# Attention and mixture of experts on one core: expert ids to registers without a check, and writes of q and k ahead of the stacks

### Which function is being tuned?

```python
# x: [4, 1024, 256] f32
x = layernorm(x + attention(x))   # 16 heads of 16; row q sees every key k <= q + 64
x = layernorm(x + moe(x))

def moe(x):                       # 16 experts, 4 per token, and 2 shared ones
    scores = sigmoid(x @ router_weight.T)
    sc = scores + e_bias          # the best 2 of 4 groups by their top-2 sum, then the best 4 experts in them
    tidx = top4(masked(sc)); tw = scores[tidx] / sum(scores[tidx]) * 2.5
    y = (silu(x @ gate_w[e].T) * (x @ up_w[e].T)) @ down_w[e].T   # for every expert e
    return sum_over_tidx(tw * y) + mlp_shared(x)
```

### What was edited?

The ids are loaded to PE's registers with the option that leaves out the comparison with 0 and NE - 1 and the assert behind it. SyncE issues the writes of chunks 2, 3 and 4 ahead of the waits and reads for the stacks of round 0 and its v, in place of behind them.

```diff
             def load_experts(b, n):
                 on.wait_ge(f["unit_done"], b + 1)
                 _, regs = nc.values_load_multi_w_load_instructions(
-                    expert[b % 2][0:1, n:n + REGS], engines=[mybir.EngineType.PE], min_val=0, max_val=NE - 1)
+                    expert[b % 2][0:1, n:n + REGS], engines=[mybir.EngineType.PE], min_val=0, max_val=NE - 1,
+                    skip_runtime_bounds_check_because="the ids are counts of experts that are held to at most NE - 1")
...
             sp.dma_start(eb[:], ebias.partition_broadcast(P)).then_inc(f["w_loaded"], 16)
+            for c in range(2, 5):
+                project(c)
             for p in range(2):
                 sp.wait_ge(qk_written[p], 128)
                 sp.wait_ge(v_written[p], 16)
...
             load_v(0)
-            for c in range(2, NC - 1):
+            for c in range(5, NC - 1):
                 project(c)
             put_max(0, 0)
             project(NC - 1)
```

### Where does the old version spend its time?

The page is one execution under the profiler, slowest core; times in us unless marked ns, Lnnn a source line. Parts: engine busy times, 40 slices in busy tenths (PEclk is TensorE's granted clock), DMA queues, the critical chain, the costliest instruction groups (busy, mean ns, idle before and its releaser), DMA issues.

```text
span 1254.9 us, 24541 instructions
## 1 busy us (share of the span) xinstructions
PE 1056.3 (84%) x8451; PEld 590.1 (47%) x8451; DVE 863.1 (69%) x1833; ACT 626.5 (50%) x1409; POOL 469.5 (37%) x682
## 2 busy tenths in 40 slices
PE   7696999989777998988997779888898776998895
PEld 4353333344422555544554445454555445654463
DVE  6486787777884666788667676687567556587453
ACT  4323677766444555654555456554455463322332
POOL 7552111152156102223444633214625630286332
PEclk9897999999897999999999899999999898998998
DMA  5753257420123433234366634232636643443320
GB/s 177 214 173 109 69 198 267 125 68 26 49 89 116 62 92 76 58 71 97 98 155 113 169 75 89 61 76 79 150 94 137 181 104 70 136 121 107 90 76 21
DMA packets 181078, 136.07 MB, mean 108 GB/s; under 512 B 105152, under 2 KB 156096, under 8 KB 180960
## 3 DMA queue, kind: packets, MB, share of 16 engines
q1 hardware_dynamic: 170112, 106.17, 33.2%
q0 software_dynamic: 9216, 25.18, 6.4%
q10 hardware_dynamic: 1632, 3.15, 0.9%
HBM read 54.55 MB, written 60.88 MB: 92 GB/s over the span
## 4 chain that ended last, share of the span: by engine, by line
PE 50%; DVE 17%; POOL 12%; issue 11%; ACT 5%; SPq 3%; DMA 2%; DVEq 0%; POOLq 0%; ACTq 0%
PE bank L752 10%; PE bank L575 10%; PE bank L559 8%; PE bank L546 7%; DVE a_mx L1275 5%; POOL a_pool L1076 4%; PE bank L765 3%; PE bank L709 2%; POOL a_QS L1068 2%; POOL rows L1061 2%; ACT a_PT L1137 2%; POOL a_PT L1020 2%; PE bank L659 1%; SPq L838 1%; PE bank L723 1%
## 5 line engine op out<-in xcount | busy, mean ns | idle before, releaser
L1275 DVE TENSOR_REDUCE a_mx<-bank 128x1 f32<-128x512 f32 (+3 forms) x720 | 423.8, 619 | 224.2 <-PE bank L549 144.9
L1137 ACT ACTIVATE a_PT<-bank 128x512 f32<-128x512 f32 (+4 forms) x832 | 374.7, 497 | 224.9 <-PE bank L559 221.3
L559 PE MATMUL bank<-a_QS,a_KS 113*128 113x512 f16 (+4 forms) x832 | 279.8, 344 | 40.3 <-DVE a_mx L1275 32.7
L1020 POOL TENSOR_SCALAR_AFFINE_SELECT a_PT<-a_PT 128x256 f32<-128x256 f32 (+1 forms) x288 | 111.5, 394 | 471.8 <-ACT a_PT L1137 471.1
L546 PE MATMUL bank<-a_KS,a_QS 112*128 112x512 f16 (+4 forms) x832 | 264.6, 340 | 10.4 <-DMA a_KS<-k_dram 5.6
L575 PE MATMUL bank<-a_PT,a_VG 128*17 128x512 f32 (+4 forms) x1664 | 188.3, 527 | 26.6 <-POOL a_PT L1020 26.6
L752 PE MATMUL bank<-e_xt,a_W 128*128 128x128 f16 x1728 | 139.6, 231 | 40.1 <-issue 28.7
L752 PEld LDWEIGHTS bank<-e_xt,a_W 128*128 x1728 | 118.5, 102 | 67.9 <-issue 52.4
L559 PEld LDWEIGHTS bank<-a_QS,a_KS 113*128 113x128 f16 x832 | 82.8, 101 | 121.6 <-DVE a_mx L1275 65.4
L546 PEld LDWEIGHTS bank<-a_KS,a_QS 112*128 112x128 f16 x832 | 81.2, 100 | 103.0 <-ACT a_PT L1137 64.5
L1223 ACT ACTIVATE e_tq<-bank 128x256 f32<-128x256 f32 x96 | 36.8, 383 | 173.1 <-PE bank L752 172.9
(11 more groups left out here) (176 smaller groups left out, 1476.8 us busy)
## 6 DMA issues: line engine op xcount, KB each, us to landing
outs<-e_ys SPq DMA_DIRECT2D x72, 256.0 KB, 2.9
rows<-a_pool SPq DMA_DIRECT2D x48, 256.0 KB, 3.2
a_QS<-c_dram SPq DMA_DIRECT2D x32, 256.0 KB, 3.3
q_dram<-p_qk SPq DMA_DIRECT2D x32, 128.0 KB, 2.1
k_dram<-p_qk SPq DMA_DIRECT2D x32, 128.0 KB, 2.3
v_dram<-p_vs SPq DMA_DIRECT2D x8, 512.0 KB, 3.6
a_QS<-q_dram SPq DMA_DIRECT2D x64, 64.0 KB
a_KS<-k_dram SPq DMA_DIRECT2D x64, 64.0 KB
```

The costliest lines, as they stand in the source:

```text
L559: pe.matmul(ps[:, 0:(qc + 1) * CH - q0], KS[p][0:MR + 1, kt // NT, h % 2, kt % NT * P:kt % NT * P + P], QS[p][0:MR + 1, qc, h, q0 - qc * C ...
L1020: pool.affine_select(out=a, in_=a, compare_op=ALU.is_ge, fill=0.0, base=q0 - (kt * P - WIN), pattern=[[0, 2], [1, w]], channel_multiplier= ...
L1137: act.activation(PT[(G + i) % 2][:, h, 0:w], bank("ST", G, i, h)[:, 0:w], ACT.Exp)\
L1275: dve.tensor_reduce(mx[:, piece, t // NT, heads[0]:heads[0] + n, t % NT], bank("S", G, u)[:, 0:n * w].rearrange("p (h k) -> p h k", h=n), ...
```

### How long did it take before?

| what | value |
|---|---|
| median of 3 runs | 1260.3 us (1251.3 to 1264.51) |
| profiled execution, its own time | 1256.9 us |
| its span | 1254.9 us |
| PE busy | 1056.3 us, 84% |
| PEld busy | 590.1 us, 47% |
| DVE busy | 863.1 us, 69% |
| ACT busy | 626.5 us, 50% |
| POOL busy | 469.5 us, 37% |
| chain that ended last, PE / DVE / POOL / issue | 50% / 17% / 12% / 11% |

### What did the forecast say?

The prediction took the projection stage to be bound by the order of SyncE's transfers, not by an engine. 11 us from the writes plus 8 us from the ids made 19 us, or 1241 us, with a range of 1227 to 1254 us.

### What happened to the run time?

New time over old: 0.9668, so faster.

The changed kernel takes 1218.06 us (median of 4 runs, 1214.61 to 1220.75) where the kernel before takes 1260.91 us (median of 4, 1251.3 to 1264.51). The ratio is 0.9668, with a 95% interval of 0.9615 to 0.9721, so about 42 us are gone, with an interval of 35 to 49 us.

A forecast was written before the change was run, and what follows sets the result against it.

The forecast's parts named there:

- the price of the checks: Ahead of the expert matmuls: dropping comparisons and asserts while the id loads stay was counted as 8 us gained.
- I take half of the wait, 14 us: Ahead of the expert matmuls: half of PE's 28.7 us wait for issue goes, as the id loads themselves stay.
- Other waits take part of it back, count 8 us: Behind the id loads: waits such as exp and maxima take back part of the 14 us, leaving 8 us.
- What is left of the writes, about 11 us: Projection stage: the gain from earlier writes, less 3 us, is about 11 us and carries to the end.
- the 14 us put down for stall and clock: Projection stage: PE's stall of 12.0 us goes, and about 2 us from PE's work at the lower clock.
- about 37: SyncE's queue in the projection stage: with the writes first, chunk 2 leaves at about 37 us, not 47.83 us.
- 55 to 65: SyncE's queue: the stacks go out at about 55 to 65 us, and are wanted near 60 when chunk 6 starts.
- the 3 us for scores that wait for the stacks: Projection stage: 3 us taken off for scores waiting for the stacks and for the writes of chunk 5 behind them.

### Why was the prediction wrong?

The prediction was 1241 us, with a range of 1227 to 1254 us: 11 us from the writes and 8 us from the ids. Measured were 1218 us. The direction was right and the size was off by more than a factor of two; the step that failed is the price of the checks.

**The main cause is the check of the ids in PE's sequencer.** A check is a comparison and an assert for each id; with the unchecked load alone the kernel went from 1262.5 to 1219.7 us (ratio 0.967, interval 0.9615 to 0.9724), as much as the whole change (0.9668). Left out in every second load, it brought 26 us. Each id had cost 0.281 us of the sequencer, eight in a row 2.25 us and 18 such rows 40 us, in which no matmul was handed out. Which of the two instructions of a check costs more was not tried; the same 144 checks put back in pairs cost 12 to 21 us and not 42 us.

**"I take half of the wait, 14 us": wrong, low.** The 28.7 us that PE waited for issue ahead of the routed matmuls were nearly all checks: 2.7 us are left. The load itself, which was taken for the other half, takes 0.59 us of some 3.2 us from load to first matmul, and is mostly hidden behind matmuls that PE still has to finish: where every second load was left unchecked, PE was idle for 0 to 0.9 us behind such a load, and for 1.1 to 2.9 us behind a checked one. The durations stood in the trace of the kernel before, at the line of the load: 18 loads of 0.59 us against 144 comparisons of 0.146 us and 144 asserts. That line alone would have set the share. Besides, that row counts only the 13 places where issue ended last. All idle time ahead of the routed matmuls was 40.1 us, and it fell to 12.4 us with the unchecked load alone, by 27.7 us.

**"Other waits take part of it back, count 8 us": wrong, the sign.** On balance nothing was taken back. With the unchecked load alone PE's time not busy fell by 27.3 us in all, and ahead of the routed matmuls by 27.7 us: of the other waits some grew, by 9.7 us in all, and some shrank, by 9.2 us. On top of it PE's busy time fell by 15.6 us with the same matmuls: the time at half clock fell from about 148 to 104 us, and 12.2 of the 15.6 us fall where one of the two kernels was at the lower clock. Nine of the 26 falls in the kernel before had begun within 6 us after a load of ids; with the unchecked load alone there were 18 falls and none of these. The sum of both, 42.9 us, is the difference of the spans (1254.9 and 1212.0 us). The Trainium skill, in "TensorE: Matmul & The Clock Gate", section "Wait — 56ns, not 53.3ns?", has PE's sequencer at 1.2 GHz whatever the array does; the trace of the kernel before agrees: the comparison of one id takes 146 ns in the middle case, and the three of the 144 that ran at the lower clock took 146 ns as well.

**"What is left of the writes, about 11 us": wrong, high by a factor of two.** With the writes moved alone the kernel was 5.8 us faster (ratio 0.9954, interval 0.9923 to 0.9985). The gain ahead of the stacks came as forecast: the 14 us put down for stall and clock were 14.0 us (chunk 6 starts at 57.1 in place of 71.1 us). So did the times of issue (chunk 2 at 36.4 us for "about 37", the stacks from 56.5 to 65.6 us for "55 to 65"). The term that was mis-sized is the 3 us for scores that wait for the stacks: it was 8.3 us. PE waited 6.4 us for them, and the clock fell again, so that the next 15 matmuls took 3.55 us to start in place of 1.85 us. The lead of 14.0 us was 5.7 us behind them. With these reads left out the wait was gone, the 15 matmuls took 1.85 us, and PE was 8.3 us further at that place.

**Why the two parts do not add up.** Alone they gave 42 and 5.8 us, together 42 us. The intervals are some 7 us to each side of the 42 us, so this is not resolved by the times. The traces show one place: the changed kernel leads the one with the unchecked load alone by 5.4 us behind the first scores and by 5.7 us still at about 940 us, and by 0.9 us thirty microseconds on. In between one instruction of DVE takes 6.1 us beside a run of POOL's, and PE waits 8.2 us:

```profile
PE bank L766 <- DVE a_O L1327: 8.2, 1, 8.2
```

With the unchecked load alone PE waits 3.2 us there. With only every second load unchecked, and with the reads for the stacks left out, it waits 8.5 and 7.7 us as in the changed kernel. That this eats the writes' gain in every execution was not tested.

### What carries over to other kernels?

Time of an engine's sequencer becomes time of the engine when it comes in lumps longer than the work that the engine still holds: here eight checks of 2.25 us against 0.2 to 2.1 us of matmuls that PE still held when a load began. Look at the register, assert and load instructions of a line whose matmuls wait for "issue", multiply their start-to-start spacing by their count, and leave them out or, where a check must stay, spread it: the same 144 checks cost some 42 us in lumps of eight and 12 to 21 us in pairs, so spreading helps and is not free. A short stop that recurs costs more than its length where the clock falls behind it, here half as much again. When a transfer is moved ahead in a queue, price what stands behind it by the queue's own spacing; a hole that is filled may only move.

### What did the runs show of the hardware that was not expected?

**The load of registers.** Eight ids from SBUF to registers took 0.59 us in the middle case, and 0.587 us at least. "DMA: Bandwidth & Descriptors" of the Trainium skill, section "Latency and other measured facts", gives a floor of about 600 ns for such a load; the trace agrees.

**A run of POOL's instructions can hold DVE up from its start to its end.** In the changed kernel, by the chain of work (start, us, what) and by the timeline of POOL:

```profile
960.75 6.14 DVE e_R L1531
```

```profile
961.12 5.47 POOL L1042 TENSOR_TENSOR e_R<-e_R,a_bo 128x256 f32<-128x256 f32 x8
```

The same instruction of DVE takes 0.49 us just before. It starts 0.4 us ahead of eight additions of POOL and ends 0.3 us behind the last of them, and PE waits 8.2 us for what DVE does next. In the kernel before the same happens to another of its instructions, which takes 5.00 us in place of 0.42 us. With the ids alone changed it does not: POOL's additions take 6.9 us and DVE works between them.

```profile
967.01 6.89 POOL L1040 TENSOR_TENSOR e_R<-e_R,a_bo 128x256 f32<-128x256 f32 x8
```

```profile
968.44 0.26 DVE L1320 RECIPROCAL a_rec<-bank 128x16 f32<-128x16 f32 x1
968.73 0.42 DVE L1325 TENSOR_TENSOR a_O<-bank,a_rec 128x256 f32<-128x256 f32 x1
969.08 0.77 DVE L1511 TENSOR_TENSOR e_hl<-e_hf,e_hh 128x256 f16<-128x256 f32 x1
969.77 0.41 DVE L1536 BATCH_NORM_STATS2 e_st<-e_R 128x6 f32<-128x256 f32 x1
```

"SBUF — State Buffer" of the Trainium skill, section "SBUF: two separate sides", says that GpSimd and a DVE instruction with two operands in SBUF share a pair of ports that one of them, the one that starts first, holds for a whole instruction. The DVE instructions that are stretched here do read two operands in SBUF. In the kernel before POOL's additions had started first (at 1003.10 us, the stretched instruction at 1003.91), as the page has it; in the changed kernel DVE had, by 0.4 us, and was shut out all the same, so the trace does not agree there, as far as POOL's times, which are rough, can tell. With the ids alone changed an instruction of the same line also starts 0.4 us ahead of POOL's additions and takes 0.83 us. That the loser can be shut out through eight instructions in one case and gets between them in another is what these traces add: in five of the seven traces one instruction of DVE takes 5.0 to 6.1 us beside these additions, in two none does. What decides between the two was not tried, and that the ports are the cause is the page's account, which no run here tests.
